# Expert tiles fetched through a map of places, and K reported ready by half of the heads, in a fused two-layer attention and expert kernel

## The chip, the cores and the metric

The kernel runs on one core of a Trainium2 chip. The metric is the device time of the whole program in microseconds (us). TensorE is called PE below (its weight loads PEld), VectorE DVE, ScalarE ACT, GpSimd POOL; SP only issues DMA transfers, and SPq or POOLq is an engine's issuing side.

## The reference, cut to what matters

```python
x = x + L0_xattn(layernorm(x), ctx_2048)            # 32 batches of 100 rows, 16 heads of 16, 1444 keys
x = x + L0_ffn(layernorm(x))                        # weights looked up in a table of 16 values
x = x + L1_xattn(layernorm(x), ctx_2048, mask)      # 8-bit quantised Q and output projections
x = x + L1_ffn(x)                                   # 12 experts, 3 for each row
...
probs = softmax(x @ Wr + br);  top_vals, top_idx = top_k(probs, 3);  ew = softmax(top_vals)
for e in range(12):
    sel = top_idx == e
    w_e = sum(where(sel, ew, 0)) / max(sel.sum(), 1)
    out += sel.any(-1) * w_e * (relu(x @ w1[e] + b1[e]) @ w2[e] + b2[e])
...                                                 # then a gate by batch: times 0.2 where phi > 0.7
```

## The kernel before

**The attention part** fills most of the span. One iteration takes one batch through two slots: slot A has layer 0's attention of batch b as its main job and layer 1's preparation of batch b-1 as its side job, slot B the reverse. A slot has 48 steps g. At each step PE computes scores (L679) for two blocks of 128 keys, ACT takes the exponential (L1012), POOL the rest that bf16 leaves (L1241), and PE multiplies by V in two passes three steps later (L698, L700); where the last block of keys comes, those matmuls have 36 rows in place of 128. Between them lie, at steps written out by hand in lists, the side job's K and V projections (L719, L724), the small chains of LayerNorm, projections and the first feed-forward (L757, L763, L814), and the **maxima**.

The maxima give every query's largest score before the exponentials. For each head of 16 there are three units u: PE multiplies Q by 482 (or 480) keys (L746), and DVE takes the maximum from PSUM (L1392), through two banks, so that unit u waits for the reduction of u-2. Units 0 to 30 or 31 belong to the side job and are placed by `SIDE_AT`, the others belong to the main job of the next slot and are placed by `MAIN_AT`. Of `MAIN_AT` and `SIDE_AT` together, 35 different steps of slot A and 36 of slot B have at least one unit; at all 71 steps the units stand between other matmuls.

`khat` and `qhat` have 128 partitions: 0 to 63 carry the heads of half s = 0 and 64 to 127 those of half s = 1; the part of `qhat` for a head is zero in the other half's rows, so that a unit multiplies all 128 rows. K is put together in `khat` by 18 transfers a slot, which SP issues in order as the chunks of K are done, nine for s = 0 and then nine for s = 1; all add to one semaphore. Unit u has s = (u // 3) % 2. The first side unit, at step 17, waits for all 18.

Once in each iteration SP also writes a block of zeros to `xd_dram` (L519), 32 times in all.

**The expert part** comes after the last batch. X (3200 rows, 25 tiles of 128) is normalised, DVE and PE work out each row's three experts and its three places `pos` in a list sorted by expert (49 expert tiles of 256 places), ending at L1739; DVE then finds the expert of each tile (L1744) and raises `AT_PLACES`. Meanwhile the 24 weight matrices are loaded into four stages; ACT makes the high bf16 part (L1172), and the low part comes from POOL for the first `W_POOL = 8` (L1301) and from DVE for the other 16 (L1751), after `AT_PLACES`. POOL then scatters the rows to their places in DRAM with 75 indirect transfers (L1307). When all have landed, SP reloads X (3200 KB, L623) and loads the tiles (L627), four ahead. In the loop over 49 tiles PE turns tile t+1 (L939), multiplies by w1 (L951) and, one tile later, by w2 (L966, L968); ACT evacuates and POOL makes the low part of the hidden values (L1312). Finally POOL gathers each row's three results (L1318), DVE sums them, and a small gate and the output follow.

Of the kernel before, what the change touches and what calls it, by code (L numbers as in the profile page):

```python
# [178 lines left out]
def program(nc, a, out, ctx, sem, sems):  # L179
# [121 lines left out]

    ytmp = [sb(p2, f"ytmp{i}", [128, 2, 128], F32) for i in range(2)]
# [25 lines left out]
    iota_i = sb(p2, "iota_i", [1, CT], I32)  # L328
    iota_f = sb(p2, "iota_f", [1, CT], F32)
# [27 lines left out]
    khat_ready = sems("khat_ready")  # L357
# [30 lines left out]
    disp = sem("disp")  # L388
# [39 lines left out]
    def _(sp):  # L428
# [63 lines left out]
        def load_khat(l, b):  # L492
            for i in range(6):
# [20 lines left out]

        def zero_rows(b):

            rows = xd_dram.rearrange("(b p r) d -> b p r d", b=B, r=4)[b]
            zero = zero_row[:, :].rearrange("p (u c) -> p u c", u=1)
            sp.dma_start(rows, zero.to_broadcast([ZERO_ROWS // 4, 4, 2 * D])).then_inc(out_sem, 16)  # L519

        def slot_a(b):
# [103 lines left out]
        def load_slots(t):  # L625
            wait(sp, e["yT_mm"], NT + t - 3 if t >= 4 else 0)
            sp.dma_start(yin[t % 4], xd_dram[t * TW:(t + 1) * TW, :].rearrange("(s p) d -> p s d", p=128)).then_inc(w_in[t % 4], 16)  # L627

# [17 lines left out]
    def _(te):  # L646
# [82 lines left out]
        def maxima(l, b, u, masked):  # L729
# [16 lines left out]
            te.matmul(o, qhat[l][:, j, s, :], khat[l][:, j, c * MC:c * MC + n],  # L746
# [172 lines left out]

        te.wait_ge(e["routed"], AT_PLACES)  # L920
# [12 lines left out]
        def turn_slots(t):  # L933
            te.wait_ge(w_in[t % 4], 16 * (2 * E // 4) + 16 * (t // 4 + 1))
# [37 lines left out]
        turn_slots(0)  # L972
        for t in range(CT):
# [25 lines left out]
    def _(ac):  # L999
# [178 lines left out]
        for i in range(4, W_POOL):  # L1178
# [3 lines left out]
        for i in range(W_POOL, 2 * E):  # L1182
# [23 lines left out]
        ac.wait_ge(e["logits"], NT + 2)  # L1206
# [637 lines left out]
```

## Time and profile before

| what | value |
|---|---|
| median of 3 runs | 5259.56 us (5255.93 to 5265.57) |
| time of the profiled execution | 5263.94 us |
| its span, first to last instruction | 5262.2 us |
| around the span | 1.7 us |
| mean granted TensorE clock | 0.896 of 2.4 GHz |
| busy share PE / DVE / POOL / ACT | 81% / 70% / 60% / 48% |

The span is what the trace covers; the execution's time is 1.7 us longer. Attention takes it up to about 4524 us, the expert part from there to the end.

### The profile page before, as it was taken

The page shows a single profiled execution, that of the slowest core. Times are in us where ns is not written, and L with a number is a line of the kernel's source. Part 1 is how long each engine was busy: PE and PEld are TensorE (multiplying, and loading weights), DVE is VectorE, ACT ScalarE, POOL GpSimd, SP SyncE. Part 2 cuts the span into 40 slices and gives each one's busy share as a digit, 9 for nine tenths or more (in the row PEclk, how much of TensorE's full clock was granted, in tenths as well). Part 3 has the DMA queues.
Part 4 walks back from the last instruction along what each step waited for, and adds up shares of the span by engine and source line. Part 5 has one row for each costly group of instructions (what it writes and reads, how often), then busy time and mean ns, then how long its engine had stood idle before and what let it go on. Part 6 is the DMA issues. An engine that isn't in the chain of part 4 may idle for free.

```text
span 5262.2 us, 120608 instructions
## 1 busy us (share of the span) xinstructions
PE 4257.9 (81%) x46825; PEld 3110.9 (59%) x46825; DVE 3661.9 (70%) x6726; ACT 2505.6 (48%) x5142; POOL 3159.0 (60%) x3414
## 2 busy tenths in 40 slices
PE   3358888888889888888889898998888887509992
PEld 1136666666666666666666666666666664406662
DVE  5957777777777777777777777777777775621113
ACT  1235555555555555555555555555555553413330
POOL 1416666666666666666666666666666664662225
PEclk8569999999999999999999999999999998559995
DMA  3254444444444444444443344334444432332223
GB/s 86 68 144 79 85 85 85 84 86 86 82 85 84 85 84 83 83 83 83 83 84 83 83 83 83 83 83 83 83 83 83 83 70 38 92 140 85 66 65 104
DMA packets 398713, 444.62 MB, mean 84 GB/s; under 512 B 103116, under 2 KB 374276, under 8 KB 394052
## 3 DMA queue, kind: packets, MB, share of 16 engines
q1 hardware_dynamic: 387428, 398.71, 35.4%
q10 hardware_dynamic: 3520, 18.48, 1.3%
q0 software_dynamic: 7200, 19.67, 1.1%
q8 instruction: 381, 6.24, 0.5%
q14 instruction: 184, 1.51, 0.1%
HBM read 178.96 MB, written 95.68 MB: 52 GB/s over the span
## 4 chain that ended last, share of the span: by engine, by line
PE 53%; DVE 25%; POOL 10%; issue 5%; ACT 3%; DMA 3%; SPq 1%; POOLq 0%; DVEq 0%; ACTq 0%
PE bank L746 9%; DVE mx L1392 9%; PE bank L724 8%; POOL rest L1241 7%; PE bank L679 7%; PE bank L698 5%; PE bank L719 5%; PE bank L951 3%; PE bank L814 3%; PE bank L700 3%; PE bank L763 3%; PE bank L966 2%; DVE k_parts L1420 2%; DVE shift L1458 2%; POOL xd_dram L1307 2%
## 5 line engine op out<-in xcount | busy, mean ns | idle before, releaser
L1241 POOL TENSOR_TENSOR rest<-probs 128x400 bf16<-128x400 f32 x3072 | 2768.8, 920 | 1489.3 <-ACT probs L1012 1481.1
L1392 DVE TENSOR_REDUCE mx<-bank 100x1 f32<-100x482 f32 (+1 forms) x3072 | 1906.0, 651 | 560.1 <-PE bank L746 549.0
L1012 ACT ACTIVATE probs<-bank 128x400 f32<-128x400 f32 x3072 | 1510.3, 503 | 1564.0 <-PE bank L679 1523.3
L746 PE MATMUL bank<-khat,qhat 128*100 128x482 bf16 (+1 forms) x3072 | 1191.5, 413 | 452.2 <-DVE mx L1392 356.7
L698 PE MATMUL bank<-v_mem,probs 128*128 128x33 bf16 (+1 forms) x12288 | 1202.1, 183 | 65.3 <-POOL rest L1241 59.2
L700 PE MATMUL bank<-v_mem,rest 128*128 128x33 bf16 (+1 forms) x12288 | 1174.8, 179 | 0.0
L679 PE MATMUL bank<-qhat,khat 128*128 128x200 bf16 x6144 | 1109.1, 265 | 38.3 <-DMA qhat<-m_parts 19.6
L698 PEld LDWEIGHTS bank<-v_mem,probs 128*128 128x128 bf16 (+1 forms) x12288 | 967.1, 99 | 240.0 <-POOL rest L1241 120.4
L700 PEld LDWEIGHTS bank<-v_mem,rest 128*128 128x128 bf16 (+1 forms) x12288 | 871.0, 99 | 62.4 <-issue 0.5
L679 PEld LDWEIGHTS bank<-qhat,khat 128*128 128x128 bf16 x6144 | 574.4, 106 | 320.0 <-issue 70.0
L746 PEld LDWEIGHTS bank<-khat,qhat 128*100 128x100 bf16 x3072 | 358.3, 127 | 631.9 <-DVE mx L1392 518.4
L719 PE MATMUL bank<-c_parts,wk 128*128 128x512 bf16 x2304 | 627.8, 383 | 22.5 <-DVE k_parts L1420 11.4
L724 PE MATMUL bank<-wv,c_parts 128*128 128x256 bf16 x4608 | 641.9, 277 | 2.0 <-DVE v_mem L1424 1.9
L724 PEld LDWEIGHTS bank<-wv,c_parts 128*128 128x128 bf16 x4608 | 457.3, 101 | 85.7 <-issue 3.0
L1420 DVE SCALAR_TENSOR_TENSOR k_parts<-bank,bk,k_parts 128x512 bf16<-128x512 f32 x384 | 284.8, 742 | 137.3 <-ACT k_parts L1028 137.3
L719 PEld LDWEIGHTS bank<-c_parts,wk 128*128 128x128 bf16 x2304 | 217.4, 101 | 156.7 <-DVE k_parts L1420 15.1
L1028 ACT ACTIVATE k_parts<-bank,bk 128x512 bf16<-128x512 f32 x384 | 263.9, 687 | 79.5 <-PE bank L719 30.1
L1035 ACT ACTIVATE v_mem<-bank 128x512 bf16<-128x512 f32 x384 | 238.8, 622 | 118.8 <-PE bank L724 104.1
L1424 DVE TENSOR_TENSOR v_mem<-bank,v_mem 128x512 bf16<-128x512 f32 x384 | 263.2, 685 | 36.9 <-ACT v_mem L1035 36.8
L1312 POOL TENSOR_TENSOR arena<-arena 128x1280 bf16<-128x1280 f32 x49 | 113.7, 2321 | 288.7 <-ACT arena L1202 288.7
L1764 DVE TENSOR_TENSOR acc<-bank,arena 128x256 f32<-128x256 f32 x98 | 41.6, 425 | 308.3 <-ACT arena L1192 308.3
L1202 ACT ACTIVATE arena<-bank,b1a 128x256 f32<-128x256 f32 x245 | 104.8, 472 | 213.2 <-PE bank L951 212.7
(247 smaller groups left out, 4076.2 us busy)
## 6 DMA issues: line engine op xcount, KB each, us to landing
khat<-k_parts SPq DMA_DIRECT2D x1152, 128.0 KB, 6.3
c_dram<-c_parts SPq DMA_DIRECT2D x32, 1536.0 KB, 6.3
c_parts<-c_dram SPq DMA_DIRECT2D x96, 512.0 KB, 4.2
ctx_t<-in_ctxT SPq DMA_DIRECT2D x32, 1444.0 KB, 6.3
v_mem<-in_mask ACTq DMA_DIRECT2D x32, 564.1 KB
arena<-in_w SPq DMA_DIRECT2D x24, 640.0 KB, 5.6
xd_dram<-zero_row SPq DMA_DIRECT2D x32, 392.0 KB
acc<-xd_dram SPq DMA_DIRECT2D x49, 256.0 KB, 2.8
```

The costliest lines, as they stand in the source:

```text
L679: last = te.matmul(o, khat[l][:, j, (t + n) * 128:(t + n + 1) * 128], qhat[l][:, j, :, :].rearrange("p s q -> p (s q)"), start=not masked, ...
L698: te.matmul(o, pb[0:r, 2 * c + 1:2 * c + 256:2], v, start=(t + n == 0 and s == 0), stop=False, skip_group_check=True)
L700: last = te.matmul(o, rest[0:r, g % 4, c:c + 128], v, start=False, stop=(t + n == KT - 1), skip_group_check=True)
L719: last = te.matmul(kv_bank[i % 2][:, :], wk[l][:, pw, k, s * 128:s * 128 + 128], c_parts[:, pc, k, c * 512:c * 512 + 512], start=(n == 0), ...
L724: last = te.matmul(kv_bank[i % 2][:, half * D:(half + 1) * D], c_parts[:, pc, k, t * 128:t * 128 + 128], wv[l][:, pw, k, :], start=(n == 0 ...
L746: te.matmul(o, qhat[l][:, j, s, :], khat[l][:, j, c * MC:c * MC + n], start=not masked, stop=True).then_inc(m_mm[l], 1)
L1012: nc.scalar.activation(probs[:, g % 4, 0:4 * S], sc_bank[g % 2][:, 0:4 * S], ACT.Exp).then_inc(exp_done[l], 1)
L1028: nc.scalar.activation(k_parts[:, s, 0, c * 512:c * 512 + 512], kv_bank[i % 2][:, :], ACT.Identity, bias=bk[l][:, s:s + 1]).then_inc(kv_hi ...
L1241: po.tensor_tensor(rest[:, g % 4, 0:4 * S], probs[:, g % 4, 0:4 * S], hi, ALU.subtract).then_inc(res_done[l], 1)
L1392: ve.tensor_reduce(mx3[:, h, s * 4 + jj, c:c + 1], mx_bank[u % 2][0:S, 0:min(MC, T - c * MC)], AX.X, ALU.max).then_inc(m_red[l], 1)
L1420: ve.scalar_tensor_tensor(k_parts[:, s, 1, c * 512:c * 512 + 512], kv_bank[i % 2][:, :], bk[l][:, s:s + 1], k_parts[:, s, 0, c * 512:c * 5 ...
L1424: ve.tensor_tensor(vhat[l][:, t:t + 2, :, HD:2 * HD], kv_bank[i % 2][:, :].rearrange("p (n h d) -> p n h d", n=2, h=H), vhat[l][:, t:t + 2 ...
```

## The change

In the expert part nothing is scattered. The split rows go to a plain array `y_dram` in five transfers. Every place is written as 128 times a high plus a low number, one-hot matrices of both are made (DVE the plain ones and one multiplied by the tile's number, POOL one multiplied by the partition's number), and 75 matmuls sum them up to a map from place to row. Each expert tile then fetches its 256 rows by two indirect gathers on POOL's queue, four tiles ahead. POOL makes 20 of the weights' low parts and DVE 4; the four come after the map. In the attention part K's readiness has one semaphore for each half; unit 0 waits for the first and unit 3 for the second, and so a unit multiplies only its half's 64 rows; ACT's first chunk of each half of K and the first scores wait for these semaphores too. The zero rows are gone.

```diff
-ZERO_ROWS = CT * TW // B
-SLOT_ROWS = ZERO_ROWS * B
+SC = CT * SUBS
...
                     sp.dma_start(khat[l][p:p + HD, :, c * 512:c * 512 + 512],
-                                 k_parts[:, s, part, c * 512:c * 512 + 512]).then_inc(khat_ready[l], 16)
+                                 k_parts[:, s, part, c * 512:c * 512 + 512]).then_inc(khat_ready[s][l], 16)
...
-                zero_rows(side)
...
+        for c in range(5):
+            sp.wait_ge(lo_done, 5 + c + 1)
+            sp.dma_start(y_dram.rearrange("(n p) d -> p n d", p=128)[:, 5 * c:5 * c + 5, :],
+                         y_rows[:, 5 * c:5 * c + 5, :]).then_inc(out_sem, 16)
         for i in range(4, 2 * E):
             load_weight(i)
-        sp.wait_ge(disp, 16 * TOPK * NT)
-        sp.wait_ge(o_ev, W_DVE)
-        sp.wait_ge(lo_done, 10 + W_POOL)
-        sp.wait_ge(e["routed"], AT_PLACES)
+        sp.wait_ge(hot_dve, MAP_READY)
         sp.dma_start(X[:, :, :], x3_rows).then_inc(x_io[4], 16)
...
             if u == 0:
                 te.wait_ge(qhat_ready[l], 16 * 8 * (b + 1))
-                te.wait_ge(khat_ready[l], 16 * 18 * (b + 1))
...
+            if u in (0, 3):
+                te.wait_ge(khat_ready[s][l], 16 * 9 * (b + 1))
...
-            te.matmul(o, qhat[l][:, j, s, :], khat[l][:, j, c * MC:c * MC + n],
+            te.matmul(o, qhat[l][64 * s:64 * s + 64, j, s, :], khat[l][64 * s:64 * s + 64, j, c * MC:c * MC + n],
...
+        for r in range(TOPK):
+            te.wait_ge(hot_dve, 3 * r + 3)
+            te.wait_ge(pool_pro, N_PRO + N_CST + r + 1)
+            for n in range(NT):
+                last = te.matmul(bank[4][:, 0:2 * SC], hot_lo[r % 2][:, n, :], hot_w[r % 2][:, n, :, :].rearrange("p k c -> p (k c)"),
+                                 start=(r == 0 and n == 0), stop=(r == TOPK - 1 and n == NT - 1), skip_group_check=True)
+            last.then_inc(e["logits"], 1)
...
         def turn_slots(t):
-            te.wait_ge(w_in[t % 4], 16 * (2 * E // 4) + 16 * (t // 4 + 1))
+            te.wait_ge(got_in[t % 4], 16 * SUBS * (t // 4 + 1))
...
         turn_slots(0)
+        te.wait_ge(o_ev, W_DVE)
+        te.wait_ge(lo_done, 10 + W_POOL)
...
-        for i in range(4, W_POOL):
+        for i in range(4, W_EARLY):
             w_high(i)
         ac.wait_ge(e["routed"], AT_TOP)
         nc.scalar.activation(ex3, ew, ACT.Exp).then_inc(e["exp"], 1)
-        for i in range(W_POOL, 2 * E):
+        for i in range(W_EARLY, 2 * E):
             w_high(i)
...
-        for n in range(NT):
-            for r in range(TOPK):
-                po.indirect_dma_start(xd_dram, bass.IndirectOffsetOnAxis(ap=pos_i[:, r, n:n + 1], axis=0),
-                                      y_rows[:, n, :], None).then_inc(disp, 16)
+        po.wait_ge(e["small"], 3)
+        for r in range(TOPK):
+            po.wait_ge(hot_dve, 3 * r + 1)
+            if r >= 2:
+                po.wait_ge(e["logits"], NT + r)
+            po.wait_ge(out_sem, 80)
+            po.tensor_tensor(hot_w[r % 2][:, :, 1, :], hot_hi[r % 2],
+                             part_b[:, :].rearrange("p (u n) -> p u n", u=1).to_broadcast([128, NT, SC]), ALU.mult).then_inc(pool_pro, 1)
+
+        def fetch(t):
+            wait(po, e["yT_mm"], NT + t - 3 if t >= 4 else 0)
+            for h in range(SUBS):
+                c = t * SUBS + h
+                po.indirect_dma_start(yin[t % 4][:, h, :], None, y_dram,
+                                      bass.IndirectOffsetOnAxis(ap=map_i[:, c:c + 1], axis=0)).then_inc(got_in[t % 4], 16)
+
+        po.wait_ge(hot_dve, MAP_READY)
+        for t in range(4):
+            fetch(t)
         for t in range(CT):
+            if t + 4 < CT:
+                fetch(t + 4)
             po.wait_ge(h_done, 5 + 2 * E + (t + 1) * HT)
...
+        for r in range(TOPK):
+            if r >= 2:
+                ve.wait_ge(pool_pro, N_PRO + N_CST + r - 1)
+                ve.wait_ge(e["logits"], NT + r)
+            ve.tensor_tensor(hot_hi[r % 2], over_last(hi_b[:, r, :], SC), along(iota_b[:, 0:SC]), ALU.is_equal).then_inc(hot_dve, 1)
+            ve.tensor_tensor(hot_lo[r % 2], over_last(lo_b[:, r, :], 128), along(iota_b[:, :]), ALU.is_equal).then_inc(hot_dve, 1)
+            ve.wait_ge(hot_dve, 3 * r + 1)
+            ve.tensor_tensor(hot_w[r % 2][:, :, 0, :], hot_hi[r % 2], over_last(iota_b[:, 0:NT], SC), ALU.mult).then_inc(hot_dve, 1)
         link(ve.memset(te_f[:, :], 0.0))
...
+        ve.wait_ge(e["logits"], NT + 1 + TOPK)
+        link(ve.tensor_copy(map_f[:, :], bank[4][:, SC:2 * SC]))
+        link(ve.scalar_tensor_tensor(map_f[:, :], bank[4][:, 0:SC], 128.0, map_f[:, :], ALU.mult, ALU.add))
+        ve.tensor_copy(map_i[:, :], map_f[:, :]).then_inc(hot_dve, 1)
...
-W_POOL = 8
+W_POOL, W_EARLY = 20, 10
+MAP_READY = 3 * TOPK + 1
```

Ahead of the one-hot matrices DVE has four small operations on 75 elements (high and low part of the places), and ahead of the logits it copies two iotas that POOL has made. SC is 98 (49 tiles by 2).

## Rows read from the trace of the kernel before

**Rows 1.** The page: busy times, granted clock by slice, chain by engine.

```profile
PE 4257.9 (81%) x46825; PEld 3110.9 (59%) x46825; DVE 3661.9 (70%) x6726; ACT 2505.6 (48%) x5142; POOL 3159.0 (60%) x3414
...
PEclk8569999999999999999999999999999998559995
...
PE 53%; DVE 25%; POOL 10%; issue 5%; ACT 3%; DMA 3%; SPq 1%; POOLq 0%; DVEq 0%; ACTq 0%
```

**Rows 2.** Windows: attention (20 iterations), then the expert part; busy per engine, PEclk, DMA.

```profile
1000.00:3600.00 2600.00, 2320.18 (x27152) 1718.34 (x27150) 2029.02 (x3812) 1414.01 (x2913) 1745.54 (x1977) 0.95 0.41 84
...
4650.00:4700.00 50.00, 0.00 (x0) 0.00 (x0) 3.02 (x3) 1.99 (x2) 38.42 (x39) 0.50 0.26 105
...
4744.00:5140.00 396.00, 381.80 (x2940) 269.16 (x2940) 72.18 (x147) 142.43 (x343) 113.72 (x49) 0.99 0.21 65
```

**Rows 3.** The chain of waits from 1000 to 3600 us, by line.

```profile
by line: PE bank L746 11.7%; DVE mx L1392 10.5%; PE bank L724 10.1%; PE bank L679 9.1%; POOL rest L1241 8.4%; PE bank L698 6.6%; PE bank L719 6.1%; PE bank L700 4.3%; PE bank L814 4.1%; issue 4.1%; PE bank L763 3.3%; DVE k_parts L1420 2.7%;
```

**Rows 4.** Waits of PE from 1000 to 3600 us: total us, times, longest.

```profile
PE bank L746 <- DVE mx L1392: 167.5, 306, 1.4
PE bank L746 <- issue: 42.0, 26, 3.6
```

**Rows 5.** Timeline of PE around matmuls of 36 rows: start, us, instruction, shapes.

```profile
1049.28 0.18 PE L698 MATMUL bank<-v_mem,probs 128*128 128x33 bf16 x1
1049.31 0.18 PE L700 MATMUL bank<-v_mem,rest 128*128 128x33 bf16 x1
1049.42 0.19 PE L698 MATMUL bank<-v_mem,probs 36*128 36x33 bf16 x1
1049.46 0.17 PE L700 MATMUL bank<-v_mem,rest 36*128 36x33 bf16 x1
1049.57 0.19 PE L698 MATMUL bank<-v_mem,probs 128*128 128x33 bf16 x1
```

**Rows 6.** Timeline of PE: a maximum before full-width work, and before a 24-column transpose.

```profile
1057.99 0.38 PE L746 MATMUL bank<-khat,qhat 128*100 128x480 bf16 x1
1058.21 0.34 PE L679 MATMUL bank<-qhat,khat 128*128 128x200 bf16 x2
...
1089.14 0.39 PE L746 MATMUL bank<-khat,qhat 128*100 128x482 bf16 x1
1089.45 0.21 PE L751 MATMUL bank<-identb,m_nat 100*24 100x100 bf16 x1
```

**Rows 7.** One iteration: K's transfers and the zero rows on SP, PE's first side unit.

```profile
1041.84 15.49 SPq L504 DMA_DIRECT2D khat<-k_parts  x18
1062.23 0.58 PE L746 MATMUL bank<-khat,qhat 128*100 128x482 bf16 x2 [1.81 <-issue]
1093.41 0.89 SPq L519 DMA_DIRECT2D xd_dram<-zero_row  x1
```

**Rows 8.** Timeline from the places to the first expert tile.

```profile
4616.84 0.20 DVE L1739 CAST pos_i<-x_mem 128x75 int32<-128x75 f32 x1
4617.41 3.49 DVE L1744 SCALAR_TENSOR_TENSOR te_f<-iota_f,ctl,te_f 1x49 f32<-1x49 f32 x12
4622.24 5.77 POOL L1307 DMA_INDIRECT xd_dram<-acc,pos_i  x1 [30.91 <-DVE te_i L1746]
4631.73 1.34 POOL L1307 DMA_INDIRECT xd_dram<-acc,pos_i  x1 [0.30 <-issue]
4730.03 2.35 DMA xd_dram<-acc,pos_i
4732.81 11.24 DMA acc<-xd_dram
4744.10 1.04 PE L939 MATMUL bank<-identb,acc 128*128 128x128 bf16 x8 [137.15 <-DMA acc<-xd_dram]
4746.53 0.85 PE L951 MATMUL bank<-acc,w1a 128*128 128x256 bf16 x3
```

**Rows 9.** The same DVE operations beside POOL's low parts and after the last of them.

```profile
4588.50 2.83 POOL L1301 TENSOR_TENSOR w2a<-arena,w2a 128x1280 bf16<-128x1280 f32 x1
4583.32 2.76 DVE L1700 SCALAR_TENSOR_TENSOR x_mem<-x_mem 128x300 f32<-128x300 f32 x1
4592.70 0.47 DVE L1700 SCALAR_TENSOR_TENSOR x_mem<-x_mem 128x300 f32<-128x300 f32 x1
```

**Rows 10.** Costs for the new operations: low parts, other POOL work, PE's sums, transfers.

```profile
4650.76 1.49 DVE L1751 TENSOR_TENSOR w1a<-arena,w1a 128x1280 bf16<-128x1280 f32 x1 [0.72 <-ACT w1a L1172]
L1241 POOL TENSOR_TENSOR rest<-probs 128x400 bf16<-128x400 f32 x3072 | 2768.8, 920 | 1489.3 <-ACT probs L1012 1481.1
L1312 POOL TENSOR_TENSOR arena<-arena 128x1280 bf16<-128x1280 f32 x49 | 113.7, 2321 | 288.7 <-ACT arena L1202 288.7
4603.74 3.21 PE L915 MATMUL bank<-x_mem,ones_b 128*128 128x288 bf16 x24
arena<-yd_dram,pos_i POOLq DMA_INDIRECT x75, 2.7
x_mem<-x_dram SPq DMA_DIRECT2D x1, 3200.0 KB, 11.0
```

More of the change, by code:

```diff
@@ L300, in program @@
     red = x_mem[:, 2860:2860 + NT]
+    hi_f = top
+    hi_b, lo_b = (x_mem[:, 2635 + i * 38:2635 + i * 38 + 38].bitcast(BF16)[:, 0:TOPK * NT].rearrange("p (r n) -> p r n", r=TOPK)
+                  for i in range(2))
+    acc_mem = acc[:, :, :].rearrange("p n d -> p (n d)")
+    hot_lo = [x_mem[:, 2900 + i * 64 * NT:2900 + (i + 1) * 64 * NT].bitcast(BF16).rearrange("p (n c) -> p n c", n=NT)
+              for i in range(2)]
+    hot_w = [acc_mem[:, i * SC * NT:(i + 1) * SC * NT].bitcast(BF16).rearrange("p (n k c) -> p n k c", n=NT, k=2)
+             for i in range(2)]
+    hot_hi = [m.bitcast(BF16).rearrange("p (n c) -> p n c", n=NT)
+              for m in (x_mem[:, 0:SC // 2 * NT], acc_mem[:, 2 * SC * NT:2 * SC * NT + SC // 2 * NT])]
     ytmp = [sb(p2, f"ytmp{i}", [128, 2, 128], F32) for i in range(2)]
@@ L328, in program @@
     iota_i = sb(p2, "iota_i", [1, CT], I32)
+    iota_row = st6[:, :, :].rearrange("p n k -> p (n k)")[:, 0:128].bitcast(I32)
+    iota_col = st6[:, :, :].rearrange("p n k -> p (n k)")[:, 128:129].bitcast(I32)
+    iota_b = sb(p2, "iota_b", [128, 128], BF16)
+    part_b = sb(p2, "part_b", [128, 1], BF16)
+    map_f = sb(p2, "map_f", [128, SC], F32)
+    map_i = sb(p2, "map_i", [128, SC], I32)
     iota_f = sb(p2, "iota_f", [1, CT], F32)
@@ L356, in program @@
     kv_hi, kv_mm, kv_lo = sems("kv_hi"), sems("kv_mm"), sems("kv_lo")
-    khat_ready = sems("khat_ready")
+    khat_ready = [sems(f"khat_ready_{h}") for h in ("low", "high")]
     qhat_ready = sems("qhat_ready")
@@ L513, in load_max @@
                              m_parts[h][12 * s:12 * s + 12, :]).then_inc(m_rows[h][l], 16)
[L515 to L519, printed above, removed]
         def slot_a(b):
@@ L671, in scores @@
                 te.wait_ge(qhat_ready[l], 16 * 8 * (b + 1))
-                te.wait_ge(khat_ready[l], 16 * 18 * (b + 1))
+                for s in range(2):
+                    te.wait_ge(khat_ready[s][l], 16 * 9 * (b + 1))
             if g % (G // 2) == 0:
@@ L1025, in high @@
                 if c == 0:
-                    pl, v = count_before(l, b, 16 * 18, 16 * 18 - 1)
-                    wait(ac, khat_ready[pl], v)
+                    pl, v = count_before(l, b, 16 * 9, 16 * 9 - 1)
+                    wait(ac, khat_ready[s][pl], v)
                 nc.scalar.activation(k_parts[:, s, 0, c * 512:c * 512 + 512], kv_bank[i % 2][:, :], ACT.Identity,
@@ L1680, in _ @@
         ve.tensor_copy(wp2b[:, :], wp2[:, 0:1].to_broadcast([128, 128])).then_inc(e["small"], 1)
-        ve.wait_ge(pool_pro, N_PRO + 3)
+        ve.wait_ge(pool_pro, N_PRO + 5)
+        link(ve.tensor_copy(iota_b[:, :], iota_row))
+        link(ve.tensor_copy(part_b[:, :], iota_col))
         ve.tensor_copy(iota_f[:, :], iota_i[:, :]).then_inc(e["small"], 1)
@@ L1739, in _, with along @@
         link(ve.tensor_copy(pos_i[:, :, :], pos))
+        link(ve.tensor_scalar(hi_f, pos, 1.0 / 128, 0.5 / 128 - 0.5, ALU.mult, ALU.add))
+        link(ve.tensor_scalar(hi_f, hi_f, MAGIC, -MAGIC, ALU.add, ALU.add))
+        link(ve.tensor_copy(hi_b, hi_f))
+        link(ve.scalar_tensor_tensor(lo_b, hi_f, -128.0, pos, ALU.mult, ALU.add))
+        def along(ap):
+            return ap.rearrange("p (u c) -> p u c", u=1).to_broadcast([128, NT, ap.shape[1]])
+        ve.wait_ge(e["small"], 3)
+        ve.wait_ge(out_sem, 80)
+        for r in range(TOPK):
[6 more added lines that the diff above has]
+            ve.tensor_tensor(hot_w[r % 2][:, :, 0, :], hot_hi[r % 2], over_last(iota_b[:, 0:NT], SC), ALU.mult).then_inc(hot_dve, 1)
         link(ve.memset(te_f[:, :], 0.0))
@@ L1774, in _ @@
         for n in range(NT):
-            ve.wait_ge(got_in[n % 4], 48 * (n // 4 + 1))
+            ve.wait_ge(got_in[n % 4], 16 * SUBS * len(range(n % 4, CT, 4)) + 48 * (n // 4 + 1))
             link(ve.tensor_scalar(acc[:, n, :], got[n % 4][0], gate[:, 0, n:n + 1], None, ALU.mult))
@@ L1800 @@
 N_DMA = 21
-N_CONST = 13
+N_CONST = 12
 N_SMALL = 8
-N_CST = 7
+N_CST = 9
+N_HOT = N_CST + TOPK
 N_PRO = 5
```

40 lines of the change are left out of this document (15 added, 25 removed).

## The prediction

> **What bounds the kernel now.** I read the page first [rows 1]: PE is busy 81% of the span and carries 53% of the chain, DVE 25%, POOL 10%. Then the windows [rows 2], since the two parts of the kernel have different limits. In the attention part PE is busy 2320 of 2600 us at a mean clock of 0.95, and 20 iterations take 2600 us, 130 each. From 4650 to 4700 PE does nothing and POOL is busy 38 of 50 us. In the tile loop PE is busy 382 of 396 us. So the change meets two stages bound by PE and one that waits for POOL. The chain within the attention part [rows 3] runs through PE's lines for 55% (11.7 + 10.1 + 9.1 + 6.6 + 6.1 + 4.3 + 4.1 + 3.3), through DVE's maxima and K parts for 13%, through POOL's rest for 8%. Waits of PE [rows 4] are small: 167.5 us for DVE's reductions and 42.0 us ("issue", 26 times) at a maximum for something the profile does not name; the timeline shows it at the first side unit, 1.81 us, when the 18 transfers of K, issued over 15.5 us from 1041.84, have just landed [rows 7].
>
> **K by halves.** The first nine transfers are issued in half the time, some 7.7 us earlier than the last, so unit 0 no longer waits. Unit 3 is placed two steps later (a step is 130/96 = 1.35 us), at about 1063.1 in the iteration of rows 7, where the stall ended at 1062.23: no new wait. 42.0/20 = 2.1 us per iteration go. Some comes back, since DVE catches up during the stall; I take 1.5, bounds 0 and 2.1. Over 32 iterations: 48 us (0 to 67). The zero rows free SP for 0.89 us an iteration [rows 7], and a transfer of 392 KB; the Q loads behind them are needed only by later units and by the next slot, so I take 0, at most 0.89 x 32 = 28 us if Q were late. One more wait on PE's queue, for unit 3, has nothing late behind it.
>
> **Maxima of 64 rows.** This is the step that I think decides. The trace has no matmul of 64 rows, but it has shorter and narrower ones. From one 33-column matmul of 128 rows to the next takes 0.03 us (1049.28 to 1049.31); from one of 128 rows to one of 36 takes 0.11 (1049.31 to 1049.42), inside the pair of 36 rows 0.04, and back to 128 again 0.11 (1049.46 to 1049.57) [rows 5]. Each change of shape so costs 0.08 us, in both directions. A full maximum hands over to the scores after 0.22 us, but to a transpose of 24 columns after 0.31 [rows 6]: 0.09, with a long matmul in front. The Trainium skill says the same (TensorEngine Tiling (Array Packing), Key Properties): a change of tiling mode, not of the tile alone, drains the engine. By that rule 64 rows are another mode than 128, and the trace agrees for 36 rows and for 24 columns.
>
> The units stand at 35 + 36 = 71 places of an iteration, each between other matmuls, so 142 changes. An entry costs nothing where PE waited anyway: 306/20 = 15 times [rows 4]. 127 x 0.083 = 10.5 us of PE's time per iteration. How much reaches the end? PE carries 55% of the chain [rows 3], and with half of issue's 4.1% some 57%: 10.5 x 0.57 = 6.0 us. The rest falls where DVE or POOL is what the chain runs through. Bounds: 0 (64 rows do not change the mode, or the 280 us in which PE is not busy take it up) and 10.5. Over 32 iterations: +192 us (0 to 336).
>
> **From the places to the first tile.** Before: pos_i at 4617.0, first hidden matmul at 4746.5, 129.5 us [rows 8]. It consists of the search for tile experts (to 4622.2), 75 scatters (to 4730.0), landing 2.35, X and tile loads 11.24 and two turns. After:
>
> 1. Places come later. POOL makes 12 more low parts, and DVE's operations with two inputs in SBUF wait for each: 2.76 us beside POOL, 0.47 after it; POOL's own 2.32 becomes 2.83 [rows 9, 10]. Two fall before `AT_TOP` (ACT's W_EARLY = 10), ten between it and the places. 12 x 2.32 = 27.8; about 4.0 run while DVE waits for PE's sums and about 2.8 under reductions: +21 us (10 to 28). The Trainium skill (SBUF — State Buffer, Who interferes with whom) has this as an exclusive lock for a whole instruction, and the trace agrees.
> 2. Four small operations: 1.0 us.
> 3. One-hot matrices. A DVE operation with two inputs takes 1.49 us for 1280 elements and 0.47 for 300, thus 0.16 + n/960: 2.71 for 2450, 3.49 for 3200. Three rounds of 2.71 + 3.49 + 2.71 are 26.7 us. POOL takes 0.92 for 400 and 2.32 for 1280 [rows 10], so 4.2 for 2450, three times 12.6. Since both want two inputs, I let them exclude each other: 39.3 us. Bounds 26.7 (side by side) and 14 (bf16 at twice the speed, which no row here shows for two inputs).
> 4. PE's last 25 sums: 24 with a mean of 144 columns took 3.21 us; with 196 at this stretch's clock of 0.50 [rows 2], that is 1.2 GHz, 196/1200 = 0.163 each, 25 of them 4.1. The search for tile experts, 4.3, now runs beside it. With the map's three operations 5.1 us. The first 50 sums lie under the matrices.
> 5. Fetch. Four gathers as the first four scatters (4622.24 to 4633.07), 10.8 us; landing 2.7 [rows 8, 10]; a turn 0.8: 14.3 us. X's reload (11.0) starts at the same moment on another queue and ends before. DVE's four low parts (6 us) and POOL's low parts, for which PE now waits, are over by then.
>
> Sum: 21 + 1.0 + 39.3 + 5.1 + 14.3 = 80.7 against 129.5: -49 us (-35 with item 1 at 28 and the gathers late by 7; -72 with 14 in item 3 and item 1 at 21).
>
> Hidden: the five stores of 3.2 MB go while POOL still makes its first low parts at 2.8 us each, so weight 4 is not needed sooner than before; if they delayed it, up to 9 us. In the loop, POOL has two gathers (2.5 us) and a low part (2.3) in a tile time of 396/49 = 8.1 us; what is late next would be the w2 matmuls, which have the next tile's 4 us of w1 matmuls as cover. W_DVE, W_EARLY and the iotas add under 2 us.
>
> **Sum.** The profiled execution took 5263.9 us (span 5262.2, around it 1.7). 5263.9 + 192 - 48 - 49 = 5358.9; the median of the runs lies 4.4 below the profiled one, so **5355 us**, own range 5290 to 5450.
>
> **Rivals.**
>
> - *64 rows cost nothing.* The mode does not change at 64 rows, or PE's idle time takes the drains up. For: PE is not busy 280 us of 2600, more than 20 x 10.5 = 210; 167.5 us of waits for DVE could shrink. Against: rows 5, and 55% of the chain on PE, so that the waits are local. Then 5263.9 - 48 - 49 - 4 = 5163, faster. It decides from a price per iteration below 97/32 = 3.0 us, half of mine.
> - *Units of different halves overlap.* Where two units in a row have s = 0 and s = 1, both could run at once. In an iteration 96 - 71 = 25 pairs of units stand together, about a third of them across the halves, 8 x 0.2 = 1.6 us: with the first rival 5112, with mine 5304. The Trainium skill has it so (TensorE: Matmul & The Clock Gate, Part 3, What overlaps and what doesn't; matmuls in different row groups run side by side). No row here shows two such matmuls.
> - *The full price, or the clock.* PE pays 10.5 us with no cover: 5263.9 + 336 - 97 - 4 = 5499. If in addition the gaps let the granted clock of the attention part fall from 0.95 to 0.90 [rows 2], with 5% of 130 us on 57% of the chain another 3.7 x 32 = 118.
> - *K's second half is late.* Unit 3 then waits where unit 0 did: the gain of 48 is gone, 5403.
>
> **Chances.** My forecast with the late second half 0.55; full price or clock 0.14; no cost, with or without overlap, 0.26; a sum near zero 0.05. Range 5160 to 5505: it leaves out about 0.1 on each side, as the case of no cost gives 5163 and lower, the full price 5499 and more. A change below 0.2% could not be told from none. Faster 0.27, same 0.04, slower 0.69.
>
> **What would show it.** Maxima in the form 64*100; the time from a maximum's start to the next matmul 0.30 in place of 0.22, and into one 0.11 after V's matmuls; an iteration of 134 to 135 us; no "issue" wait at L746 of 1.8 us. In the tail, DVE's routing operations at 2.8 us up to the places at about 4638 plus the shift; matrices over 39 us; first hidden matmul 81 us after the old pos_i. Wrong would make me: 0.22 unchanged after a maximum of 64 rows; PE's waits for DVE shrinking by as much as the drains add; a clock that falls more often.

## The result, and the profile after

The changed kernel takes 5451.65 us (median of 4 runs, 5447.43 to 5453.55) where the kernel before took 5262.57 (4 runs, 5255.93 to 5270.33) on the same chip: a ratio of 1.0353, interval 1.0333 to 1.0374. It is 3.5% slower, 189 us. The forecast was 5355 us, +95 on the profiled execution. The sign held, and so did the wide range (5160 to 5505), but the result lies 1.65 us outside the forecast's own range (5290 to 5450), and about half of the loss was not in the sum.

First the page of the kernel after: busy times, granted clock by slice, chain by engine. The last line is the costliest group of PE's that the change touches (busy us, mean ns, then idle time before it).

```profile
PE 4737.1 (87%) x46900; PEld 3220.4 (59%) x46900; DVE 3671.2 (67%) x6732; ACT 2523.2 (46%) x5142; POOL 3212.2 (59%) x3453
...
PEclk8568888899888899888888998899998888659995
...
PE 69%; DVE 20%; issue 4%; POOL 3%; DMA 2%; ACT 1%; SPq 0%; DVEq 0%; POOLq 0%; ACTq 0%
...
L749 PE MATMUL bank<-khat,qhat 64*100 64x482 bf16 (+1 forms) x3072 | 1246.5, 449 | 294.9 <-DVE mx L1420 273.4
```

Against [rows 1] PE is busy 479 us longer with nearly the same number of instructions, its share of the chain has gone from 53% to 69%, and the clock shows 8 where it showed 9. The windows of the kernel after, attention and tile loop (columns as in rows 2):

```profile
1000.00:3600.00 2600.00, 2469.16 (x25573) 1681.95 (x25571) 1888.31 (x3592) 1339.92 (x2740) 1630.21 (x1858) 0.89 0.37 77
...
4934.00:5330.00 396.00, 380.25 (x2928) 268.36 (x2926) 71.48 (x146) 142.26 (x343) 200.79 (x141) 1.00 0.22 64
```

In the same 2600 us of attention PE executes 25573 matmuls where [rows 2] have 27152, is busier, and has a mean clock of 0.89 where it had 0.95. The tile loop is as it was. The chain of waits in the attention part, by line, and PE's waits there (total us, times, longest):

```profile
by line: PE bank L749 17.0%; PE bank L681 14.3%; PE bank L721 12.1%; PE bank L726 11.2%; PE bank L700 8.1%; DVE mx L1420 7.6%; PE bank L702 5.4%; PE bank L817 4.2%; PE bank L766 3.5%; issue 3.1%; POOL rest L1253 1.5%; DVE shift L1486 1.4%; 
```

```profile
PE bank L749 <- DVE mx L1420: 109.8, 170, 1.3
PE bank L760 <- DVE q_int L1500: 15.0, 16, 1.0
```

POOL's rest carried 8.4% of the chain [rows 3] and carries 1.5% now. All of PE's waits together were 273.6 us in this window and are 129.0; the "issue" wait of 42.0 us at the maxima [rows 4] is gone. Now PE's timeline around units, as [rows 5] and [rows 6] show it for 128 rows:

```profile
1008.90 0.19 PE L700 MATMUL bank<-v_mem,probs 36*128 36x33 bf16 x1
1008.90 0.40 PE L749 MATMUL bank<-khat,qhat 64*100 64x482 bf16 x1
1008.94 0.17 PE L702 MATMUL bank<-v_mem,rest 36*128 36x33 bf16 x1
...
1013.36 0.18 PE L702 MATMUL bank<-v_mem,rest 128*128 128x33 bf16 x1
1013.47 0.40 PE L749 MATMUL bank<-khat,qhat 64*100 64x482 bf16 x1
1013.80 0.82 PE L721 MATMUL bank<-c_parts,wk 128*128 128x512 bf16 x3
```

A unit starts 0.11 us after the V matmul ahead of it and hands over after 0.33. As medians over the whole trace, an entry went from 0.025 to 0.106 us and an exit from 0.222 to 0.335: 0.081 and 0.113, together 0.194 us for a place with one unit between 128-row matmuls. Beside a matmul of 36 rows there is no drain at all: both start at 1008.90. The Trainium skill (TensorE: Matmul & The Clock Gate, Part 3, The mechanism) has matmuls in different row groups side by side, and this trace agrees: of the 275 units that directly follow a unit of the other half, 102 start a median of 3 ns behind it; the others come later.

The places are not all alike. The whole trace has 2220 of them. At the 1298 with one unit between 128-row matmuls, the time from the matmul before to the matmul after went from 0.247 to 0.441 us (medians at full clock). At the 474 with two units it went from 0.520 to 0.647. At the 337 beside matmuls of 36 rows, which were a change of shape before and are none now, it fell by 0.05 (with one unit, 0.495 to 0.448). Added up over the 32 iterations, without the 111 places of three and more units where PE waits for DVE, the price is 9.2 us of PE an iteration, and 9.4 in the run with 64 rows alone.

The attention part ends (start of the last exponential) at 4751.5 us, where it ended at 4513.7: +237.8. From the last x3 operation of DVE to the end of the span it was 738.8 us and is 690.6: -48.2. The sum, +189.6, is the difference of the spans, 5451.8 and 5262.2. The expert part up to the first hidden matmul:

```profile
4852.03 2.76 DVE L1745 TENSOR_TENSOR x_mem<-x_mem 128x300 f32<-128x300 f32 x1
...
4876.79 0.20 DVE L1769 CAST pos_i<-x_mem 128x75 int32<-128x75 f32 x1
...
4878.00 2.71 DVE L1786 TENSOR_TENSOR x_mem<-x_mem,iota_b 128x2450 bf16<-128x2450 bf16 x1
4880.63 3.49 DVE L1787 TENSOR_TENSOR x_mem<-x_mem,iota_b 128x3200 bf16<-128x3200 bf16 x1
4880.85 7.39 POOL L1322 TENSOR_TENSOR acc<-x_mem,part_b 128x2450 bf16<-128x2450 bf16 x1 [12.89 <-issue]
4884.03 6.78 DVE L1789 TENSOR_TENSOR acc<-x_mem,iota_b 128x2450 bf16<-128x2450 bf16 x1
4890.73 2.70 DVE L1786 TENSOR_TENSOR acc<-x_mem,iota_b 128x2450 bf16<-128x2450 bf16 x1
...
4916.30 4.26 PE L927 MATMUL bank<-acc,x_mem 128*128 128x196 bf16 x25 [8.85 <-DVE acc L1789]
...
4921.71 2.16 POOL L1329 DMA_INDIRECT acc<-y_dram,map_i  x1 [8.03 <-DVE map_i L1800]
...
4931.35 1.03 PE L950 MATMUL bank<-identb,acc 128*128 128x128 bf16 x8 [10.78 <-DMA acc<-y_dram,map_i]
...
4934.19 5.12 PE L962 MATMUL bank<-acc,w1a 128*128 128x256 bf16 x30
```

One round of matrices takes 4890.73 - 4878.00 = 12.73 us. DVE's second and POOL's operation overlap in the listing, and so do POOL's and DVE's third; but POOL's 7.39 begins with 3.3 us under DVE's 3.49, and DVE's 6.78 is 2.7 of work behind 4.1 of POOL's. They took turns. (DVE's 2.7 of work in its third operation is that of L1786, which has the same size.)

### The profile page after: what moved, and what is told of

Same layout as the page of the kernel before. It is cut to its first block, busy times and chain, and to the rows that moved or that the text cites. A ratio compares the mean times of both kernels' runs of the same rounds, so it can differ in the third digit from the quotient of the medians.

```text
span 5451.8 us, 120798 instructions
## 1 busy us (share of the span) xinstructions
PE 4737.1 (87%) x46900; PEld 3220.4 (59%) x46900; DVE 3671.2 (67%) x6732; ACT 2523.2 (46%) x5142; POOL 3212.2 (59%) x3453
## 4 chain that ended last, share of the span: by engine, by line
PE 69%; DVE 20%; issue 4%; POOL 3%; DMA 2%; ACT 1%; SPq 0%; DVEq 0%; POOLq 0%; ACTq 0%
PE bank L749 14%; PE bank L681 11%; PE bank L721 10%; PE bank L726 9%; DVE mx L1420 7%; PE bank L700 6%; PE bank L702 4%; PE bank L817 3%; PE bank L962 3%; PE bank L766 3%; PE bank L977 2%; POOL rest L1253 2%; POOL arena L1346 1%; DVE shift L1486 1%; DVE khat L1409 1%
## 5 line engine op out<-in xcount | busy, mean ns | idle before, releaser
L749 PE MATMUL bank<-khat,qhat 64*100 64x482 bf16 (+1 forms) x3072 | 1246.5, 449 | 294.9 <-DVE mx L1420 273.4
L700 PE MATMUL bank<-v_mem,probs 128*128 128x33 bf16 (+1 forms) x12288 | 1223.6, 185 | 23.3 <-POOL rest L1253 20.2
L681 PE MATMUL bank<-qhat,khat 128*128 128x200 bf16 x6144 | 1164.6, 276 | 17.2 <-DMA qhat<-m_parts 6.6
L700 PEld LDWEIGHTS bank<-v_mem,probs 128*128 128x128 bf16 (+1 forms) x12288 | 990.5, 101 | 189.6 <-POOL rest L1253 50.9
L702 PEld LDWEIGHTS bank<-v_mem,rest 128*128 128x128 bf16 (+1 forms) x12288 | 891.2, 101 | 66.2 <-issue 11.8
L681 PEld LDWEIGHTS bank<-qhat,khat 128*128 128x128 bf16 x6144 | 457.1, 103 | 473.0 <-issue 285.0
L721 PE MATMUL bank<-c_parts,wk 128*128 128x512 bf16 x2304 | 710.7, 424 | 22.6 <-DVE k_parts L1448 11.7
L749 PEld LDWEIGHTS bank<-khat,qhat 64*100 64x100 bf16 x3072 | 352.8, 126 | 530.9 <-DVE mx L1420 426.4
L726 PEld LDWEIGHTS bank<-wv,c_parts 128*128 128x128 bf16 x4608 | 420.4, 99 | 124.4 <-issue 72.1
L962 PE MATMUL bank<-acc,w1a 128*128 128x256 bf16 x1470 | 188.7, 278 | 0.3
```

Of the source, the lines that this page charges most:

```text
L681: last = te.matmul(o, khat[l][:, j, (t + n) * 128:(t + n + 1) * 128], qhat[l][:, j, :, :].rearrange("p s q -> p (s q)"), start=not masked, ...
L700: te.matmul(o, pb[0:r, 2 * c + 1:2 * c + 256:2], v, start=(t + n == 0 and s == 0), stop=False, skip_group_check=True)
L702: last = te.matmul(o, rest[0:r, g % 4, c:c + 128], v, start=False, stop=(t + n == KT - 1), skip_group_check=True)
L721: last = te.matmul(kv_bank[i % 2][:, :], wk[l][:, pw, k, s * 128:s * 128 + 128], c_parts[:, pc, k, c * 512:c * 512 + 512], start=(n == 0), ...
L726: last = te.matmul(kv_bank[i % 2][:, half * D:(half + 1) * D], c_parts[:, pc, k, t * 128:t * 128 + 128], wv[l][:, pw, k, :], start=(n == 0 ...
L749: te.matmul(o, qhat[l][64 * s:64 * s + 64, j, s, :], khat[l][64 * s:64 * s + 64, j, c * MC:c * MC + n], start=not masked, stop=True).then_ ...
```

## The experiments

Three numbers are used for each run: the median time, the length of an iteration, and the time in an iteration at a granted clock of 1.2 GHz. The last two are means over 25 iterations of the trace, from the start of one x3 operation (DVE's sum that ends a batch's attention) to that of the next. Before, they are 130.63 and 13.4 us.

**The parts alone** (these four share 13 runs of the kernel before, median 5270.45). The expert part with units of 128 rows, PE waiting for both halves of K at unit 0, made from the kernel after:

```diff
-            if u in (0, 3):
-                te.wait_ge(khat_ready[s][l], 16 * 9 * (b + 1))
+            if u == 0:
+                for h in range(2):
+                    te.wait_ge(khat_ready[h][l], 16 * 9 * (b + 1))
...
-            te.matmul(o, qhat[l][64 * s:64 * s + 64, j, s, :], khat[l][64 * s:64 * s + 64, j, c * MC:c * MC + n],
+            te.matmul(o, qhat[l][:, j, s, :], khat[l][:, j, c * MC:c * MC + n],
```

> The changed kernel with its attention part put back: units of 128 rows, unit 0 waits for both halves of K; the expert part stays changed, the zero rows stay gone. The traces give the expert part 48 us less (738.8 to 690.6 us after the attention part's end). If the two parts add up and the zero rows are worth nothing: 5263 - 48 = 5215 us. If the zero rows cost their 0.89 us on SP in each iteration: 5187 us.

It took 5213.55 us, ratio 0.988 (0.9856 to 0.9905): -57. By the spans (5210.2 and 5262.2) it is -52, of which -48 are the tail's and -4 the attention part's, where the zero rows are missing and ACT still waits for K by halves. Four us are less than the runs of one kernel differ by (9 us here, 38 before), so they are not told from nothing. The iteration takes 130.54 us. So the expert part gives what was forecast, and the loss is in the attention part. The waits of PE from 1000 to 3600 us in this kernel:

```profile
PE bank L750 <- DVE mx L1421: 168.1, 307, 1.4
PE bank L750 <- DMA khat<-k_parts: 39.0, 21, 5.2
```

The 42.0 us that the trace of before calls "issue" [rows 4] have a name here: K's transfers.

64 rows alone, made from the kernel before:

```diff
-            te.matmul(o, qhat[l][:, j, s, :], khat[l][:, j, c * MC:c * MC + n],
+            te.matmul(o, qhat[l][64 * s:64 * s + 64, j, s, :], khat[l][64 * s:64 * s + 64, j, c * MC:c * MC + n],
```

> The kernel before with units of 64 rows and nothing else; unit 0 still waits for all 18 transfers. The attention part of the changed kernel is 238 us longer. Theory A (the halves of K give the forecast 48 us, so the 64 rows cost 286): 5549 us. Theory B (the halves give nothing, all of the 238 is from the 64 rows): 5501 us. Rival (64 rows cost only what the prediction said, and something else in the change is slow): 5263 + 192 = 5455 us.

5542.61 us, ratio 1.0482 (1.0436 to 1.0528): +272, where the sum had +192. The iteration takes 139.23 us, 8.6 more, and 34.7 of them at 1.2 GHz, where it was 13.4. Its attention window and PE's waits in it:

```profile
1000.00:3600.00 2600.00, 2449.44 (x25249) 1681.26 (x25378) 1872.20 (x3556) 1328.80 (x2718) 1622.44 (x1847) 0.87 0.37 78
```

```profile
PE bank L746 <- DVE mx L1392: 110.1, 170, 1.3
...
PE bank L746 <- issue: 4.2, 8, 1.0
```

Two things beside the drains: the clock, 0.87, and the "issue" wait at the maxima, which has already shrunk from 42.0 to 4.2 us with no change to K's semaphore.

64 rows and K by halves, the edit above and the diff's lines on `khat_ready`:

```diff
+            if u in (0, 3):
+                te.wait_ge(khat_ready[s][l], 16 * 9 * (b + 1))
```

> The kernel before with the whole change of the attention part (units of 64 rows, a semaphore for each half of K), expert part and zero rows as before. If the parts add up: 5263 + 238 = 5501 us under both theories; its difference to the run with 64 rows alone is the worth of the halves: 48 us (theory A) or 0 (theory B).

5488.24 us, ratio 1.0402 (1.0361 to 1.0443): 54 less than 64 rows alone; by the starts of the last exponential in the two traces (4791.1 and 4743.4) 48 less. The ratios' intervals still touch, so the gain is only roughly known. The iteration takes 138.24 us, with 31.1 at 1.2 GHz.

64 rows for the main job's units only (20 of the 71 places):

```diff
+            p = slice(64 * s, 64 * s + 64) if u >= SIDE_UNITS[l] else slice(0, 128)
+            te.matmul(o, qhat[l][p, j, s, :], khat[l][p, j, c * MC:c * MC + n],
```

> The kernel before with 64 rows only for the units of the main job (steps 0 to 15, 20 of the 71 places of an iteration). If each place costs alike: 20/71 of 238 to 286, that is 5330 to 5344 us. If the first steps of a slot, where PE's granted clock is lowest and DVE and POOL carry more of the chain, take the drains up: under 5290 us. If the lower clock of this stretch is what the 64 rows lengthen: over 5360 us.

5271.28 us, ratio 1.0005 (0.9989 to 1.0021), iteration 130.50: nothing. The places do not cost alike. At the first 16 steps of a slot the drains disappear, and PE waits less for DVE's maxima, 120.6 us where it was 167.5:

```profile
PE bank L747 <- DVE mx L1393: 120.6, 265, 1.3
```

**The change of shape without narrow units** (10 runs of the kernel before, median 5269.83). A small matmul of 64 rows and 8 columns, into columns of the bank that nobody reads, ahead of each unit, and the same with 128 rows; the units keep 128 rows:

```diff
+            te.matmul(mx_bank[u % 2][0:S, 496:504], qhat[l][0:64, j, s, :], khat[l][0:64, j, 0:8],
+                      start=True, stop=True, skip_group_check=True)
```

> The kernel before, with one matmul more ahead of each unit: 64 rows, 8 columns into an unused part of the unit's bank; the units keep their 128 rows. PE so changes shape at every unit, twice, while the work of the array stays. Theory G (the changes of shape and the gaps they leave are the cost, the lower clock with them): the time of the run with 64 rows alone or above it, 5540 to 5600 us, PE at 1.2 GHz for 30 to 38 us of an iteration. Theory H (64 rows lower the clock because half the array rests): the clock stays as before, 14 to 20 us an iteration, and only the changes cost: 5263 + 32 x 4 to 6 = 5390 to 5460 us.

> The same with the added matmul of 128 rows: no change of shape. Its weight load and 8 columns cost PE 0.03 to 0.12 us each, 96 times an iteration. Both theories: 5263 to 5350 us, clock as before. If it is as slow as the one with 64 rows, the added instruction and not the change of shape is the cost.

With 64 rows 5564.19 us, ratio 1.0564 (1.0534 to 1.0594); with 128 rows 5311.46, ratio 1.0078 (1.0054 to 1.0102). The iterations take 139.92 and 132.27 us: the same matmul costs 7.65 us more as soon as its rows differ from its neighbours'. And the clock stays: 13.7 and 12.8 us at 1.2 GHz. The windows, with 64 rows and with 128:

```profile
1000.00:3600.00 2600.00, 2486.01 (x26951) 1867.05 (x27076) 1875.14 (x3547) 1323.00 (x2709) 1587.21 (x1839) 0.95 0.37 78
```

```profile
1000.00:3600.00 2600.00, 2360.57 (x28521) 1802.58 (x28657) 2001.13 (x3761) 1396.34 (x2871) 1696.36 (x1945) 0.95 0.40 82
```

The time was that of the first theory and the clock that of the second: in this kernel drains alone cost time but do not bring the clock down.

**Units in pairs across the halves.** If neighbours of different halves start 3 ns apart, an order that puts every unit beside one of the other half should win back most of the loss (made from the kernel after; 45 places in place of 71):

```diff
+SIDE_AT = [[max(18, a[min(u | 1, len(a) - 1)]) for u in range(len(a))] for a in SIDE_AT]
...
-            hu, c = u // 3, u % 3
-            j, s = hu // 2, hu % 2
+            j, c, s = u // 6, u % 6 // 2, u % 2
```

> The changed kernel with the units in another order, so that neighbours belong to different halves, and placed in twos: 45 places an iteration in place of 71, the side job's first at step 18. In the trace of the changed kernel a unit of the other half starts 3 ns after its neighbour. If this holds: 26 places fewer save 26 x 0.195 = 5.1 us of PE and 48 overlaps save 48 x 0.2 less the 8 there were, 8 us; the attention part comes back to the time before or under it, total 5150 to 5230 us. If the units in one burst make PE wait for DVE instead: 5300 to 5400 us.

5401.25 us, ratio 1.0249 (1.0222 to 1.0276), iteration 136.54: 50 less than the kernel after, and far from the 5150 to 5230 that the idea promised. It lies just above the 5300 to 5400 expected if units in twos make PE wait for DVE. Its window and waits of PE, 1000 to 3600 us:

```profile
1000.00:3600.00 2600.00, 2348.65 (x25812) 1642.38 (x25945) 1934.28 (x3638) 1343.86 (x2783) 1656.36 (x1885) 0.90 0.39 77
```

```profile
PE bank L751 <- DVE mx L1421: 143.9, 375, 1.4
```

The clock is still low (28.8 us at 1.2 GHz), and the units wait for DVE 375 times, where those of the kernel after waited 170 times.

**The wait for K in a kernel of 128 rows.** The kernel of the expert part alone, with the first units of layer 1's side job up to two steps later:

```diff
- [17, 17, 18, 19, 20, 20, 22, 23, 24, 25, 26, 27, 28, 29, 30, 30, 31, 31, 33, 34, 35, 36, 37, 38, 39, 39, 40, 43,
+ [19, 19, 20, 20, 21, 21, 22, 23, 24, 25, 26, 27, 28, 29, 30, 30, 31, 31, 33, 34, 35, 36, 37, 38, 39, 39, 40, 43,
```

> Expert part changed, units of 128 rows, one wait for all of K, and the first six side units of slot A one or two steps later (19, 19, 20, 20, 21, 21 in place of 17, 17, 18, 19, 20, 20). If the stall at step 17 is worth the 54 us by which the halves told apart the two runs with 64 rows: 5214 - 54 = 5160 us. If the stall is taken up by DVE catching up: 5205 to 5214 us.

5210.35 us, ratio 0.989 (0.9859 to 0.9921), iteration 130.24. PE's waits, 1000 to 3600 us:

```profile
PE bank L750 <- DVE mx L1421: 182.8, 369, 1.4
...
PE bank L755 <- DVE m_nat L1435: 15.0, 20, 0.8
...
PE bank L750 <- DMA khat<-k_parts: 8.0, 8, 2.3
```

31.0 us of waiting for K are gone, 1.55 an iteration, the very amount that the prediction credited with 48 us. Of these, 14.7 us came back as waits for the maxima and 15.0 as a wait at L755 for DVE's folded maxima, which the run before did not have, and the end of the attention part moved from 4509.7 to 4505.3, by 4.4 us. The edit did more than take the wait away: it put the six units in twos, and the maxima waited for DVE 369 times in place of 307, so it does not say what the wait alone was worth. The medians of the two kernels (5213.55, ratio 0.988; 5210.35, ratio 0.989) are not to be told apart. These two are the fastest versions, 1.1 to 1.2% below the kernel before.

**Drains or clock** (7 runs of the kernel before, median 5262.14). First the small matmul of 64 rows at each of the 71 places once, so that the changes of shape are as many as in the 64-row kernel, with the units at 128 rows:

```diff
+            if first:
+                te.matmul(mx_bank[u % 2][0:S, 496:504], qhat[l][0:64, j, s, :], khat[l][0:64, j, 0:8],
+                          start=True, stop=True, skip_group_check=True)
```

> The kernel before with the added 64-row matmul of 8 columns only ahead of the first unit of each of the 71 places: as many changes of shape as with 64-row units, but the units work on the whole array. Theory (a lower clock with half the array makes up about half of the cost): PE at 1.2 GHz for about 14 us of an iteration, and 5263 + 272 - 130 for the clock + 30 for the added matmuls + 30 for the overlaps that 128 rows don't have = 5465 us. Rival (the low clock costs nothing, the changes of shape are all): 5540 to 5565 us, as with 64 rows or with 96 such matmuls.

5466.47 us, ratio 1.0394 (1.0366 to 1.0422), iteration 136.80, 13.2 us at 1.2 GHz. PE's timeline at one place, and the window:

```profile
1005.65 0.18 PE L700 MATMUL bank<-v_mem,rest 128*128 128x33 bf16 x1
1005.76 0.20 PE L747 MATMUL bank<-khat,qhat 64*100 64x8 bf16 x1
1005.90 0.41 PE L749 MATMUL bank<-khat,qhat 128*100 128x482 bf16 x1
1006.14 0.81 PE L719 MATMUL bank<-c_parts,wk 128*128 128x512 bf16 x3
...
1000.00:3600.00 2600.00, 2451.03 (x27228) 1851.11 (x27227) 1901.21 (x3630) 1354.62 (x2774) 1638.57 (x1882) 0.95 0.38 80
```

A place takes 0.107 us into the small matmul, 0.135 to the unit and 0.242 to what follows (medians), against 0.025 and 0.222 before: 0.237 us more where the place has 128-row neighbours, and 0.036 beside matmuls of 36 rows. Added up over the places, that is 13.6 us of PE an iteration, of which 6.2 reach its length.

Then 64 rows for the side units below 18 (29 places), and for those from 18 on (22 places):

```diff
+            p = slice(64 * s, 64 * s + 64) if u < 18 else slice(0, 128)
```

> 64 rows only for side units 0 to 17 (steps 17 to 32, 29 of the 71 places), where PE is densest. Theory (clock falls where 64-row units meet sparse PE work; here only the changes of shape cost): 1.2 GHz for 13 to 18 us of an iteration as before, 29 x 0.195 x 0.6 = 3.4 us an iteration, 5263 + 110 = 5373 us. Rival (all places alike except the main units): 29/51 of 272 = 155, 5418 us.

```diff
+            p = slice(64 * s, 64 * s + 64) if 18 <= u < SIDE_UNITS[l] else slice(0, 128)
```

> 64 rows only for side units 18 and later (steps 33 to 47, 22 of the 71 places), where the K and V chunks are over and PE has less to do. Theory: this is where the clock falls, 25 to 35 us of an iteration at 1.2 GHz, and 5263 + 272 - 110 = 5425 us. Rival: 22/51 of 272 = 117, 5380 us, and the low clock spread over both kernels.

5406.11 us, ratio 1.0274 (1.0251 to 1.0297), and 5391.01 us, ratio 1.0242 (1.0219 to 1.0265). The windows of the first and of the second:

```profile
1000.00:3600.00 2600.00, 2332.30 (x26272) 1670.79 (x26270) 1966.88 (x3682) 1365.94 (x2814) 1676.50 (x1906) 0.95 0.40 81
```

```profile
1000.00:3600.00 2600.00, 2393.38 (x26368) 1726.21 (x26369) 1980.16 (x3697) 1374.78 (x2824) 1681.68 (x1913) 0.89 0.39 81
```

Nearly the same loss, +144 and +129, of two kinds. The early units cost 4.2 us an iteration at nearly the old clock (0.95; 14.9 us at 1.2 GHz). The late units cost 4.0 us with a clock of 0.89 and 30.3 us at 1.2 GHz. So the clocks came as expected, but both times lie nearer to the rival's (5418 and 5380, all side places alike) than to the theory's (5373 and 5425). The two losses sum to 273, which is the 272 of 64 rows alone, and the main units' nothing closes the account. The "issue" wait at the maxima is 44.6 us with the early units and 12.6 with the late ones: it is the late units that shrink it.

The traces also say where the low clock lies, when every maximum is put to its step. Before, 12.6 of the 13.4 us at 1.2 GHz fall on steps 33 to 47 of the two slots. With 64 rows alone it is 23.7 us there and 11.0 more at steps 0 to 15 of the slots that follow, and still nothing at steps 16 to 32. With the late units alone, steps 0 to 15 have the matmuls of the kernel before, at 128 rows; there 8.0 us lie at 1.2 GHz where 0.1 did, and the two stretches take 56.7 us where they took 55.2.

## Why the prediction was half right

**Maxima of 64 rows: this is the step that failed.** It forecast +192 us and measured +272. Its price for one change of shape was near: 0.083 us forecast, 0.081 into a unit and 0.113 out of it measured. What was missing is the clock, which the sum put at nothing.

*The clock was left out of the sum.* It stood in a rival, on top of the full price, as something that gaps might bring about (0.95 to 0.90, 118 us). The trace shows 0.89. It is not the gaps: with the small matmul at each place there are as many changes of shape and the clock is as before (0.95, 13.2 us at 1.2 GHz). It falls where units of 64 rows stand at late steps; why half-height units do this and full ones do not, no run shows. These two windows of the kernel after are 20.5 us at 2.4 GHz and the 20.5 that follow at 1.2:

```profile
1043.00:1063.50 20.50, 19.37 (x222) 14.65 (x222) 14.56 (x30) 10.47 (x23) 11.73 (x15) 1.00 0.19 55
1063.50:1084.00 20.50, 18.32 (x146) 10.92 (x144) 12.07 (x24) 7.15 (x15) 10.83 (x13) 0.50 0.05 12
```

PE was busy 94% before the clock fell. In the second window it is busy 89% and completes two thirds as many matmuls. Size, as an estimate: scale the 6.2 us of the small matmul by 0.194/0.237, and the drains of 64 rows cost 5.1 us an iteration. The iteration grew by 8.6, so 3.5 are the clock's, 3.5/21.3 = 0.16 us for each further microsecond at 1.2 GHz. Over 32 iterations: 162 us of drains and 112 of clock, +272 measured. Two other ways lead near it. Scaled by the added-up prices, 9.4/13.6, the drains are 4.3 us and the clock 4.3. And steps 0 to 15 of the run with late units alone, which have the same matmuls as before, grew by 1.5 us for 7.8 more at 1.2 GHz: 0.19 for each, 4.1 us in all. So the clock is worth some 110 to 140 us and the drains 135 to 165; the traces do not divide them more finely.

*The drains came in under their forecast, and unevenly.* The prediction had 10.5 us of drains in an iteration and let 57% through, PE's share of the chain [rows 3]. The price was 9.4, as the places beside 36 rows, which the prediction counted as changes of shape like the others, got cheaper; about half of it, 4.3 to 5.1, came through. The waits tell where the rest can have gone: all of PE's waits were 273.6 us in 19.9 iterations and are 145.8 in 18.7 with 64 rows alone, 13.7 and 7.8 an iteration. The main units' places cost nothing; the early side places cost 4.2/29 = 0.14 each, three quarters of 0.194. The prediction's "wrong would make me" had both signs, shrinking waits and a clock that falls more often; both came.

**K by halves: the size came by luck, the mechanism did not.** -48 was forecast. Under 64 rows it gave -54 by the medians and -48 by the traces, with intervals that touch. But the argument was that unit 0 stops waiting for K, and with 64 rows alone that wait was down to 4.2 us in 2600. In a kernel of 128 rows, where the wait is there, an edit that took 31 of its 39 us away moved the attention part by 4.4 us, and 29.7 us came back as waits for DVE. Either DVE had used the wait to catch up, or the units set in twos by that edit spent the gain; the run does not tell these apart. The prediction had that bound (0 to 67) and chose 1.5 of 2.1. What the halves give in the 64-row kernel is open. The time at 1.2 GHz falls from 34.7 to 31.1 us, which at 0.16 is 0.6 us an iteration or 18 us of the 48 to 54; the two kernels' runs scatter by 41 and 37 us; the rest has no line in the trace. The zero rows, forecast at 0, are worth 4 at most by the traces, which is within the scatter.

**From the places to the first tile: held, each step within 1.5 us.** Forecast -49, measured -48.2. (The prediction's lowest case there, -72, adds up to -74 by its own terms.)

| step | forecast us | measured us |
|---|---|---|
| places later, beside POOL's low parts | 21 | 22.2 (from the last x3, 93.6 to 115.8) |
| four small operations | 1.0 | 1.0 |
| one-hot matrices | 39.3 | 38.2 (4878.0 to 4916.2) |
| last 25 sums and the map | 5.1 | 5.2 (sums 4.26, at 1.2 GHz) |
| fetch, landing, turn | 14.3 | 12.8 (4921.4 to 4934.2) |

The exclusion of DVE and POOL, the step that the sum could most easily have lost, agrees with the rows: 2.71 + 3.49 + 4.1 + 2.7 = 13.0 against a round of 12.73; side by side it would have been 8.9. The loop's POOL has two gathers more a tile, and PE is still busy 380 of 396 us.

**Units of different halves overlap: true, but worth little.** The rival counted eight such overlaps an iteration; 102 in the trace are three. They start 3 ns apart, but an order made for it gained 50 us, with the clock still low and PE waiting for DVE between the pairs.

**The sum.** Against 5262.2: 64 rows +277 by the traces (192 forecast), halves with the zero rows -40 (-48), tail -48 (-49), together +189. The two last terms were within 8 us; the 85 us that the first lacked are, by the estimate above, the clock's 110 to 140, less what the drains came in under their 192.

## What to carry to other kernels

A matmul on half of the rows did not get cheaper here: from one unit to the next of the same half takes a median of 0.243 us, as with 128 rows. Among full-width matmuls it paid 0.08 us on the way in and 0.11 on the way out, so it should be counted by places and by what stands beside each, and laid beside other narrow ones if anywhere. When an edit changes what PE executes on a stretch where the trace already shows time at 1.2 GHz, put the clock into the sum and not into a rival, and read it per stretch. A wait that a trace shows, even 2 us in each of 32 iterations, is worth its length only if no neighbour waits less because of it; move it once before crediting it.

## What the runs showed of the hardware

Full-width matmuls separated by drains kept the clock of the kernel before (0.95 in the attention part, 13 us of an iteration at 1.2 GHz), though the iteration grew by up to 9.3 us; half-height units at the late side steps took it to 0.89 and 30 us, the same kind of units at early steps left it (0.95, 15 us). A further microsecond at 1.2 GHz lengthened the iteration by an estimated 0.16 to 0.20 us. The exit from a unit of 64 rows and 482 columns (0.113 us) costs more than the entry (0.081). Between a unit and a neighbour of 36 rows or of the other half's 64 no drain shows (0 to 4 ns). A DVE operation with two bf16 inputs, one of them broadcast, took 2.71 us for 2450 elements and 3.49 for 3200, as the f32 rows of before had led to expect.
